# A gather engine that waits for its own slot, and index loads that run ahead of it

## The chip, the cores and the metric

The kernel runs on one core of one Trainium2 chip. The metric is the device time of one launch in microseconds (us). Five engines of the core work side by side, each with its own instruction stream in a fixed order: TensorE (PE in the profile, PEld for its weight loads), VectorE (DVE), ScalarE (ACT), GpSimd (POOL) and SyncE (SP). They meet only at semaphores: an instruction waits until a counter has reached a number, and another instruction or a finished DMA raises it.

## The reference

Four graph layers run one after the other over 12500 nodes with 32 features and 200000 edges, which are sorted by their destination. Each layer normalises its input, and adds what it computes to the running features.

```python
edge_index = jnp.stack([src, dst])
h = jnp.maximum(_layernorm(x, axis=-1), 0.0)
x = x + _L0_gnn_ref(h, edge_index, 3)                 # three times: mean of h[src] over the edges of a dst
h = jnp.maximum(_layernorm(x, axis=-1), 0.0)
x = x + _L1_gnn_ref(h, edge_index, ...)               # tensor product of h[src] with edge data, summed by dst
h = jnp.maximum(_layernorm(x, axis=-1), 0.0)
x = x + _L2_gnn_ref(h, Wq, Wk, Wv, Wo, edge_index)    # attention: q[dst], k[src], v[src], softmax by dst
h = jnp.maximum(_layernorm(x, axis=-1), 0.0)
x = x + _L3_gnn_ref(h, edge_index, ...)               # a small network per edge makes weights for h[src]
```

In all of them a row of a node table is fetched for each edge by its source, something is done with it, and the result is summed into the edge's destination.

## The kernel before, in words

The edges are cut into 524 supertiles (`S`) of 3 times 128 edges. Six passes go over all of them: `prop0`, `prop1` and `prop2` (the three rounds of the first layer), `tp` (the second), `at` (attention) and `cv` (the fourth). Each pass loops 131 times (`NI`) over a body of four supertiles, u = 0 to 3 (`U`), and each u has its own slot of the buffers `idx` (source numbers) and `rows` (fetched table rows). Around that stands a loop over sweeps, which for these inputs runs once.

In a pass, the work on one supertile goes like this.

- SP waits until the slot is free and then loads 384 source numbers into `idx[:, u]` (`load_idx`, L751 to L755). In `prop` the slot is free when PE has used the rows (`scattered`), in `tp` when DVE has multiplied them (`prod_ready`), in `at` and `cv` when DVE has made the message (`msg_ready`). In `tp`, `at` and `cv` SP then loads that supertile's edge data too (`sh`, `feat`, or the query window `qwin`).
- POOL waits for `idx_loaded[u]` and issues three indirect DMAs, each of which gathers 128 rows of the table (L836 to L847). They raise `gathered[u]`.
- ACT makes a one-hot matrix of the edges' destinations (L865 to L882), PE multiplies it with the rows (L1028 in `prop`, L1056 in `tp`, L1097 in `at`, L1184 in `cv`), and DVE adds the sum to the accumulator (L386) or works on the rows before that.

At the start of a pass, DVE finishes the node features, SP writes them out as the table that will be gathered from, and POOL waits for that (`table_ready`). Meanwhile DVE clears the accumulator (L359, or L478 in `at`) and then runs `open_windows` (L346 to L354): three instructions that shift the windows of destinations, the last of which is L352. They raise `window_step`, for which ACT waits before its first one-hot matrix. In `at`, SP waits for `window_step` as well before its first load (L785), because it needs the windows for `qwin`. In the other passes it does not.

Of the kernel before, what the change touches and what calls it, by code (L numbers as in the profile page):

```python
# [30 lines left out]
N, E, D = 12500, 200000, 32  # L31
NB = -(-N // P)
NP = NB * P
W = 64
NACC = NP + W
T = 3
ST = T * P
U = 4
NI = -(-E // (ST * U))
S = NI * U  # L40
EP = S * ST
# [42 lines left out]
def number(itg, u):  # L84

    return itg * U + u


def build(nc, t):
    with ExitStack() as ctx:  # L90
# [3 lines left out]
        def sem(name):  # L94
            return ctx.enter_context(nc.semaphore(name))
# [27 lines left out]
        off = sb("off", [P, S], I32)  # L123
# [5 lines left out]
        idx = sb("idx", [P, U, T], I32)  # L129
# [25 lines left out]
        qwin = sb("qwin", [2 * W, U, 2 * D], BF16)  # L155
# [28 lines left out]
        source = peak[:, SRC0:SRC0 + U * T * 48].rearrange("p (u t f) -> p u t f", u=U, t=T)  # L184
# [27 lines left out]
        def sems(name, *more):  # L212

            p = {k: sem(f"{name}_{k}") for k in
                 ("window_step", "table_ready", "onehot_step", "scattered", "done", "post_ready") + more
                 if not k.endswith("_loaded")}
            for k in ("idx_loaded", "gathered") + tuple(m for m in more if m.endswith("_loaded")):
                p[k] = [sem(f"{name}_{k}{u}") for u in range(U)]
            return p

# [3 lines left out]
        prop = [sems(f"prop{k}", "agg_free") for k in range(3)]  # L224
# [20 lines left out]
        WSTEPS = 3  # L245
# [497 lines left out]
        @block.sync  # L743
        def _(sp):
            sp.dma_start(rel[:, :, :].bitcast(I32), t["dst"]).then_inc(loaded_dst, 16)
            for out_ap, in_ap in loads:
                sp.dma_start(out_ap, in_ap).then_inc(loaded, 16)
            sp.wait_ge(node.sem, marks["n_sweeps"])
            n_sweeps = sp.value_load(n_sweeps_i[0:1, 0:1], min_val=1, max_val=NP // W)

            def load_idx(p, slot_free, itg, it, u):  # L751

                sp.wait_ge(p[slot_free], number(itg, u) + 1)
                sp.dma_start(idx[:, u, :], t["src"][bass.ds(it * U + u, 1)].rearrange("a p t -> (a p) t")
                             ).then_inc(p["idx_loaded"][u], 16)  # L755

            def every_supertile(load):
                with sp.Fori(0, n_sweeps) as w:
                    with sp.Fori(0, NI) as it:
                        for u in range(U):  # L760
                            load(w * NI + it, it, u)

            for k in range(3):
                sp.wait_ge(node.sem, marks[f"prop{k}"])
                sp.dma_start(dram_nodes(tab[k]), flat(H)).then_inc(prop[k]["table_ready"], 16)
                every_supertile(lambda *a: load_idx(prop[k], "scattered", *a))

            sp.wait_ge(node.sem, marks["tp"])
            sp.dma_start(dram_nodes(tab_tp), flat(H)).then_inc(tp["table_ready"], 16)

            def tp_load(itg, it, u):
                load_idx(tp, "prod_ready", itg, it, u)
                sp.dma_start(sh[:, u, :, :], t["sh"][bass.ds(it * U + u, 1)].rearrange("a p t k -> (a p) t k")
                             ).then_inc(tp["sh_loaded"][u], 16)
            every_supertile(tp_load)
# [8 lines left out]
            with sp.Fori(0, n_sweeps) as w:  # L784
                sp.wait_ge(at["window_step"], (w + 1) * WSTEPS)  # L785
                sp.nop(nofuse=True)
                with sp.Fori(0, NI) as it:
                    for u in range(U):
                        load_idx(at, "msg_ready", w * NI + it, it, u)
                        col = sp.value_load(off[0:1, bass.ds(it * U + u, 1)], min_val=0, max_val=NP)  # L790
                        for half, parts_of_q in ((slice(0, W), slice(0, 2 * D)), (slice(W, 2 * W), slice(2 * D, 3 * D))):
                            width = parts_of_q.stop - parts_of_q.start
                            sp.dma_start(qwin[half, u, 0:width], tab_q[bass.ds(col, W), parts_of_q]
                                         ).then_inc(at["qwin_loaded"][u], 16)


            sp.wait_ge(at["done"], 1)
            sp.dma_start(tab_den[:, :], acc[D:2 * D:DH, 0:NP]).then_inc(at["norm_moved"], 16)
            sp.wait_ge(at["norm_moved"], 16)
            sp.dma_start(den[:, :], tab_den.rearrange("h (c k) -> (h c) k", c=P // HEADS)  # L800
                         ).then_inc(at["norm_moved"], 16)
            sp.wait_ge(node.sem, marks["inverse"])
            sp.dma_start(tab_inv.rearrange("h (c k) -> (h c) k", c=P // HEADS), den[:, :]
                         ).then_inc(at["norm_moved"], 16)
            sp.wait_ge(at["norm_moved"], 48)
            for d in range(DH):
                sp.dma_start(peak[d:D:DH, 0:NP], tab_inv[:, :]).then_inc(at["norm_moved"], 16)

            sp.wait_ge(node.sem, marks["cv"])
            sp.dma_start(dram_nodes(tab_cv), flat(H)).then_inc(cv["table_ready"], 16)  # L810

            def cv_load(itg, it, u):
                load_idx(cv, "msg_ready", itg, it, u)
# [4 lines left out]
            every_supertile(cv_load)  # L818

            sp.wait_ge(node.sem, marks["out"])  # L820
            sp.dma_start(dram_nodes(t["out"]), flat(X)).then_inc(stored, 16)
            sp.wait_ge(stored, 16)


        @block.gpsimd
        def _(pool):
            pool.iota(iota[:, :], pattern=[[1, P]], base=0, channel_multiplier=0,
                      allow_small_or_imprecise_dtypes=True).then_inc(iota_ready, 1)
            pool.wait_ge(extremes, 1)
            nc.gpsimd.partition_all_reduce(base[:, :], base[:, :], P, RMAX).then_inc(extremes_all, 1)  # L830
# [3 lines left out]
            for p, source, width in ((prop[0], tab[0], D), (prop[1], tab[1], D), (prop[2], tab[2], D),  # L834
                                     (tp, tab_tp, D), (at, tab_kv, 2 * D), (cv, tab_cv, D)):
                pool.wait_ge(p["table_ready"], 16)  # L836
                with pool.Fori(0, n_sweeps) as w:
                    with pool.Fori(0, NI) as it:
                        for u in range(U):

                            pool.wait_ge(p["idx_loaded"][u], (w * NI + it + 1) * 16)
                            pool.nop(nofuse=True)
                            for j in range(T):
                                pool.indirect_dma_start(  # L844
                                    rows[:, u, j, 0:width], None, source[:, :],
                                    bass.IndirectOffsetOnAxis(ap=idx[:, u, j:j + 1], axis=0)
                                ).then_inc(p["gathered"][u], 16)  # L847
# [467 lines left out]
```

## Time and profile before

| | |
|---|---|
| median of 3 runs | 14382.22 us (14376.38 to 14383.3) |
| span of the profiled execution | 16705.8 us |
| POOL busy in it | 8989.0 us, 54% |
| PE busy | 9379.3 us, 56% |
| ACT busy | 6187.2 us, 37% |
| DVE busy | 5506.3 us, 33% |
| PE's granted clock, all stretches | 1.00 |

The span is that of one execution taken with the profiler, and it is the only time known of that execution: it is 2323.6 us longer than the median of the runs without. So durations of single instructions can be read from the trace, but waits in it have to be checked for whether the runs can have them at all. The shares are means over six passes with different limits.

### The profile page before, as it was taken

Reading aid. Unit: us, or ns where it says so; the run is one execution under the profiler, and the core shown is the slowest. Engines: PE = TensorE matmul, PEld = TensorE weight load, DVE = VectorE, ACT = ScalarE, POOL = GpSimd, SP = SyncE. Lnnn points to the kernel's source line nnn. Section 1 sums busy time; section 2 is a strip of 40 time slices with the busy share of each in tenths; the row PEclk is TensorE's granted clock in tenths of the full one; section 3 lists DMA queues with packets and bytes.
Section 4 is the critical chain, followed back from the end, with each engine's and each line's share of the span. In section 5 each row is a group of like instructions: output and inputs, shape, how many; then the busy total and the mean of one; then the engine's idle time right before and its main releaser. Section 6 shows DMA issues by size and latency. Waiting matters only on the chain.

```text
span 16705.8 us, 245730 instructions
## 1 busy us (share of the span) xinstructions
PE 9379.3 (56%) x45784; PEld 6653.6 (40%) x45784; DVE 5506.3 (33%) x18632; ACT 6187.2 (37%) x19969; POOL 8989.0 (54%) x9439
## 2 busy tenths in 40 slices
PE   1111121111121111137777777888888879999999
PEld 1111121111121111126777676566666655555555
DVE  1000000000000000012222223555555558888886
ACT  2222222222222222222222222666666644444443
POOL 5666656666656666645555552444444435555553
DMA  1000000000000000001101011111111111111111
GB/s 20 11 11 11 11 10 15 11 11 11 11 13 11 11 11 11 11 13 13 13 13 13 13 13 22 18 18 18 18 18 18 18 22 20 19 20 20 19 20 17
DMA packets 1151607, 249.51 MB, mean 15 GB/s; under 512 B 982081, under 2 KB 1125005, under 8 KB 1150381
## 3 DMA queue, kind: packets, MB, share of 16 engines
q0 software_dynamic: 301824, 180.89, 7.1%
q1 hardware_dynamic: 849744, 68.15, 3.6%
q8 instruction: 20, 0.33, 0.0%
q14 instruction: 19, 0.15, 0.0%
HBM read 232.40 MB, written 15.67 MB: 15 GB/s over the span
## 4 chain that ended last, share of the span: by engine, by line
issue 27%; PE 27%; another core or an unknown queue 23%; DVE 8%; ACT 6%; DVEq 4%; POOL 2%; DMA 2%; SPq 1%; ACTq 1%; POOLq 0%
PE psum L1056 6%; PE psum L1123 5%; ACT dist L871 3%; DVE peak L686 3%; POOL rows L844 2%; PE psum L1141 2%; DVEq L372 2%; PE psum L1132 2%; PE psum L1097 2%; PE psum L1149 2%; PE psum L1011 1%; PE psum L1110 1%; PE psum L1113 1%; ACT onehot L881 1%
## 5 line engine op out<-in xcount | busy, mean ns | idle before, releaser
L844 POOL DMA_INDIRECT rows<-tab,idx x4716 | 4450.5, 944 | 2899.8 <-issue 1615.9
L1028 PE MATMUL psum<-onehot,rows 128*33 128x64 f32 x9432 | 1330.6, 312 | 5932.9 <-DMA rows<-tab,idx 3445.5
L1028 PEld LDWEIGHTS psum<-onehot,rows 128*33 128x33 f32 x9432 | 962.7, 167 | 6300.5 <-issue 4353.6
L881 ACT ACTIVATE onehot<-dist,one 128x192 f32<-128x192 f32 (+1 forms) x3144 | 1513.0, 481 | 5016.8 <-remote 3118.5
L386 DVE TENSOR_TENSOR acc<-acc,psum 33x64 f32 (+1 forms) x2620 | 555.1, 212 | 7660.7 <-remote 3991.6
L871 ACT ACTIVATE dist<-iota,rel 128x64 f32<-128x64 f32 x9432 | 2582.4, 338 | 486.5 <-DVE off L352 218.4
L844 POOL DMA_INDIRECT rows<-tab_kv,idx x1572 | 1484.5, 944 | 1927.0 <-DMA idx<-in_src 1581.7
L844 POOL DMA_INDIRECT rows<-tab_cv,idx x1572 | 1485.3, 945 | 1513.1 <-DMA idx<-in_src 1173.3
L844 POOL DMA_INDIRECT rows<-tab_tp,idx x1572 | 1564.6, 995 | 1223.4 <-DMA idx<-in_src 777.0
L1056 PE MATMUL psum<-onehot,peak 128*96 128x64 f32 x9432 | 1728.9, 368 | 461.1 <-issue 391.4
L1056 PEld LDWEIGHTS psum<-onehot,peak 128*96 128x96 f32 x9432 | 1587.6, 275 | 605.0 <-issue 541.4
L1175 PE MATMUL psum<-w,peak 65*128 65x256 f32 x3144 | 1534.7, 661 | 0.3 <-DVE msg L711 0.3
L1175 PEld LDWEIGHTS psum<-w,peak 65*128 65x128 f32 x3144 | 969.0, 328 | 807.7 <-issue 616.6
L695 DVE TENSOR_REDUCE onehot_t<-peak 128x144 f32<-128x1152 f32 x524 | 1164.0, 2221 | 0.0
L432 DVE TENSOR_TENSOR peak<-rows,sh 128x864 f32<-128x864 f32 x524 | 555.1, 1059 | 1583.2 <-remote 915.8
L494 DVE CUSTOM_DVE_ANT_0 psum<-psum,pen 128x384 f32<-128x384 f32 x1048 | 566.8, 583 | 952.1 <-PE psum L1149 811.4
L979 ACT ACTIVATE peak<-psum,b 64x384 f32<-64x384 f32 x524 | 301.4, 575 | 1548.2 <-PE psum L1167 1501.9
L914 ACT ACTIVATE pen<-psum 96x192 f32<-96x192 f32 x524 | 168.8, 322 | 1825.3 <-remote 1281.5
L1167 PE MATMUL psum<-peak,w 32*64 32x384 f32 x1048 | 805.5, 870 | 43.2 <-DMA peak<-in_feat 43.2
L1123 PE MATMUL psum<-mrep,onehot_t 128*128 128x4 f32 x3144 | 754.3, 357 | 104.9 <-issue 97.2
L1123 PEld LDWEIGHTS psum<-mrep,onehot_t 128*128 128x128 f32 x3144 | 708.9, 325 | 136.1 <-issue 116.0
L1149 PE MATMUL psum<-parts_t,pick 12*128 12x384 bf16 x1048 | 427.7, 509 | 253.7 <-ACT parts_t L958 243.5
(143 smaller groups left out, 11460.8 us busy)
## 6 DMA issues: line engine op xcount, KB each, us to landing
rows<-tab,idx POOLq DMA_INDIRECT x4716
idx<-in_src SPq DMA_DIRECT2D x3144, 1.5 KB
rows<-tab_tp,idx POOLq DMA_INDIRECT x1572
rows<-tab_kv,idx POOLq DMA_INDIRECT x1572
peak<-in_feat SPq DMA_DIRECT2D x524, 48.0 KB
rows<-tab_cv,idx POOLq DMA_INDIRECT x1572
sh<-in_sh SPq DMA_DIRECT2D x524, 13.5 KB
qwin<-tab_q SPq DMA_DIRECT2D x524, 8.0 KB
```

Of the source, the lines that this page charges most:

```text
L386: V.tensor_tensor(window, window, psum[0:k, bank + u % 2, 0:W], ALU.add).then_inc(p["agg_free"], 1)
L494: ins = V.tensor_tensor_reduce(psum[:, 1 + k, 0:ST], psum[:, 1 + k, 0:ST], pen[:, u, :], 1.0, FLOOR, ALU.add, ALU.max, mloc[:, u % 2, k:k ...
L695: V.tensor_reduce(red[:, :, :], products.rearrange("p t (g i o) -> p (t g) o i", g=6, o=DH), AX, ALU.add).then_inc(cv["prod_step"], 1)
L844: pool.indirect_dma_start(rows[:, u, j, 0:width], None, source[:, :], bass.IndirectOffsetOnAxis(ap=idx[:, u, j:j + 1], axis=0)).then_inc(p ...
L871: ins = A.activation(dist[:, j * W:(j + 1) * W], iota[:, 0:W], ACT.Square, bias=rel[:, bass.ds(it * U + u, 1), j])
L881: A.activation(out, squares, ACT.Relu, bias=one[:, 0:1], scale=-1.0).then_inc(p["onehot_step"], 1)
L1028: ins = M.matmul(psum[0:D + 1, u % 2, 0:W], rows[:, u, j, 0:D + 1], onehot[:, u, j, 0:W], start=(j == 0), stop=(j == T - 1))
L1056: ins = M.matmul(psum[0:96, s % 2, c * W:(c + 1) * W], prod[:, s % 2, j, c * 96:(c + 1) * 96], onehot[:, s, j, 0:W], start=(j == 0), stop= ...
L1123: ins = M.matmul(psum[:, 6, j * HEADS:(j + 1) * HEADS], onehot_t[:, s, j * P:(j + 1) * P], mrep[:, s % 2, 0:D:DH], start=True, stop=True)
L1149: ins = M.matmul(psum[:, 1 + k, 0:ST], pick[:, k, :], parts_t[:, :], start=True, stop=True)
L1167: M.matmul(psum[0:MLP, 0, 0:ST], w1[:, :], feat[:, s, :], start=True, stop=True).then_inc(cv["hidden_ready"], 1)
L1175: ins = M.matmul(psum[:, 1 + 2 * (s % 2) + j // 2, j % 2 * 256:(j % 2 + 1) * 256], hidden[:, s % 2, j * P:(j + 1) * P], w2[:, :], start=Tr ...
```

## The change

SP no longer waits for a free slot before an index load. It loads `idx` for half of the body, two supertiles, with one DMA; the first two such loads of a pass are issued as soon as the windows are open, and each later one when the last gather that used this half has landed (`gathered` of u = 1 or u = 3). POOL now waits for the free slot itself, before each supertile's gathers, and for the indices only before every second one. In `tp`, `at` and `cv` SP still waits for the free slot before the edge data. The wait for `window_step` ahead of SP's loads, which only `at` had, now stands in all passes, since all use the same loop `every_supertile`.

```diff
-            def load_idx(p, slot_free, itg, it, u):
-                sp.wait_ge(p[slot_free], number(itg, u) + 1)
-                sp.dma_start(idx[:, u, :], t["src"][bass.ds(it * U + u, 1)].rearrange("a p t -> (a p) t")
-                             ).then_inc(p["idx_loaded"][u], 16)
-            def every_supertile(load):
+            def load_idx(p, it, half):
+                sp.dma_start(idx[:, half * UH:(half + 1) * UH, :],
+                             t["src"][bass.ds(it * U + half * UH, UH)].rearrange("a p t -> p a t")
+                             ).then_inc(p["idx_loaded"][half], 16)
+            def every_supertile(p, load=None):
                 with sp.Fori(0, n_sweeps) as w:
-                    with sp.Fori(0, NI) as it:
-                        for u in range(U):
-                            load(w * NI + it, it, u)
+                    sp.wait_ge(p["window_step"], (w + 1) * WSTEPS)
+                    sp.nop(nofuse=True)
+                    for half in range(2):
+                        load_idx(p, 0, half)
+                        if load:
+                            for u in range(half * UH, (half + 1) * UH):
+                                load(w * NI, 0, u)
+                    with sp.Fori(1, NI) as it:
+                        for half in range(2):
+                            sp.wait_ge(p["gathered"][(half + 1) * UH - 1], (w * NI + it) * 16 * T)
+                            sp.nop(nofuse=True)
+                            load_idx(p, it, half)
+                            if load:
+                                for u in range(half * UH, (half + 1) * UH):
+                                    load(w * NI + it, it, u)
...
             def tp_load(itg, it, u):
-                load_idx(tp, "prod_ready", itg, it, u)
+                sp.wait_ge(tp["prod_ready"], number(itg, u) + 1)
                 sp.dma_start(sh[:, u, :, :], ...
...
                         for u in range(U):
-                            pool.wait_ge(p["idx_loaded"][u], (w * NI + it + 1) * 16)
+                            if u % UH == 0:
+                                pool.wait_ge(p["idx_loaded"][u // UH], (w * NI + it + 1) * 16)
+                            pool.wait_ge(p[slot_free], number(w * NI + it, u) + 1)
                             pool.nop(nofuse=True)
```

On SP, at the start of the pass `prop0` and in its loop, the instructions stood like this. The names are tensors, `128x3` is a tile's shape, and a semaphore that is waited for stands in brackets.

```order
L765 DMA tab<-H 128x3136 [waits node]
L758 UNCONDITIONAL_BRANCH
L759 UNCONDITIONAL_BRANCH
L759 ISA
L754 ISA [waits prop0_scattered]
L754 DMA idx<-in_src 128x3
L753 REGISTER_ALU
```

With the change the same place on SP reads as follows.

```order
L778 DMA tab<-H 128x3136 [waits node]
L759 UNCONDITIONAL_BRANCH
L759 ISA
L754 DMA idx<-in_src 128x2x3 [waits prop0_window_step]
L754 DMA idx<-in_src 128x2x3
L767 UNCONDITIONAL_BRANCH
L767 ISA
L754 ISA [waits prop0_gathered1]
L754 DMA idx<-in_src 128x2x3
L754 ISA [waits prop0_gathered3]
L754 DMA idx<-in_src 128x2x3
```

The first loads moved behind `window_step`, and the others from `scattered` to `gathered`.

On POOL, the same pass had one wait ahead of each supertile's three gathers.

```order
L837 UNCONDITIONAL_BRANCH [waits prop0_table_ready]
L838 UNCONDITIONAL_BRANCH
L838 ISA
L844 DMA rows<-tab,idx 128x32 [waits prop0_idx_loaded0]
L844 DMA rows<-tab,idx 128x32 x2
L844 DMA rows<-tab,idx 128x32 [waits prop0_idx_loaded1]
L844 DMA rows<-tab,idx 128x32 x2
```

Now POOL has the free slot's wait ahead of each and the index wait ahead of every second.

```order
L851 UNCONDITIONAL_BRANCH [waits prop0_table_ready]
L852 UNCONDITIONAL_BRANCH
L852 ISA
L857 ISA [waits prop0_idx_loaded0]
L860 DMA rows<-tab,idx 128x32 [waits prop0_scattered]
L860 DMA rows<-tab,idx 128x32 x2
L857 REGISTER_ALU
L860 DMA rows<-tab,idx 128x32 [waits prop0_scattered]
L860 DMA rows<-tab,idx 128x32 x2
L857 REGISTER_ALU [waits prop0_idx_loaded1]
```

What moved is the wait for `scattered`, from SP to POOL; a register instruction came with it.

## Rows read from the trace of the kernel before

**Rows 1.** Head of the page.

```profile
span 16705.8 us, 245730 instructions
```

**Rows 2.** Windows: length; busy PE, PEld, DVE, ACT, POOL; clock, DMA share, GB/s.

```profile
58.00:2454.00 2396.00, 442.12 (x3135) 319.93 (x3136) 121.19 (x525) 670.72 (x2096) 1483.51 (x1572) 1.00 0.09 11
2518.00:4912.00 2394.00, 442.69 (x3138) 320.30 (x3138) 122.11 (x527) 670.80 (x2096) 1483.69 (x1572) 1.00 0.09 11
4974.00:7374.00 2400.00, 442.68 (x3138) 320.31 (x3138) 121.58 (x527) 670.52 (x2096) 1483.28 (x1572) 1.00 0.09 11
7468.00:10167.00 2699.00, 2112.32 (x12528) 1899.98 (x12529) 642.28 (x1046) 789.86 (x2618) 1564.45 (x1572) 1.00 0.10 13
10354.00:13586.00 3232.00, 2794.68 (x14665) 1954.19 (x14666) 1844.65 (x9951) 2041.82 (x6282) 1484.49 (x1572) 1.00 0.12 18
13718.00:16574.00 2856.00, 2703.28 (x7315) 1433.47 (x7316) 2392.18 (x5748) 1307.46 (x4716) 1484.99 (x1572) 1.00 0.15 20
```

**Rows 3.** Timeline of POOL in `prop0`, 1021 to 1032 us: start, length, idle before.

```profile
1028.94 0.94 POOL L844 DMA_INDIRECT rows<-tab,idx  x1 [0.30 <-issue]
1030.19 0.94 POOL L844 DMA_INDIRECT rows<-tab,idx  x1 [0.30 <-issue]
1031.44 0.94 POOL L844 DMA_INDIRECT rows<-tab,idx  x1 [0.30 <-issue]
```

**Rows 4.** Waits of POOL in the three `prop` passes: us in total, times, longest.

```profile
POOL rows L844 <- DMA idx<-in_src: 1283.9, 224, 66.3
```

**Rows 5.** Timeline of all engines in `prop0`, 1028.5 to 1042 us.

```profile
1032.85 0.84 PE L1028 MATMUL psum<-onehot,rows 128*33 128x64 f32 x6 [2.96 <-DMA rows<-tab,idx]
...
1039.21 0.45 ACT L881 ACTIVATE onehot<-dist,one 128x192 f32<-128x192 f32 x1 [7.85 <-remote]
1039.40 0.22 DVE L386 TENSOR_TENSOR acc<-acc,psum 33x64 f32 x1 [9.07 <-remote]
```

**Rows 6.** Timeline at the start of `prop0`, 51 to 75 us.

```profile
58.02 1.29 POOL L844 DMA_INDIRECT rows<-tab,idx  x1 [37.45 <-issue]
...
67.62 0.42 DVE L352 TENSOR_SCALAR off<-start 128x524 int32<-128x524 f32 x1
...
69.75 0.84 PE L1028 MATMUL psum<-onehot,rows 128*33 128x64 f32 x6 [55.12 <-ACT onehot L881]
...
73.81 0.94 POOL L844 DMA_INDIRECT rows<-tab,idx  x1 [0.30 <-issue]
```

**Rows 7.** Timeline at the start of `prop1`, 2511 to 2532 us.

```profile
2518.32 0.94 POOL L844 DMA_INDIRECT rows<-tab,idx  x1 [66.30 <-DMA idx<-in_src]
...
2528.09 0.43 DVE L352 TENSOR_SCALAR off<-start 128x524 int32<-128x524 f32 x1
```

**Rows 8.** Timeline at the start of `prop2`, 4967 to 4990 us.

```profile
4974.19 0.94 POOL L844 DMA_INDIRECT rows<-tab,idx  x1 [64.58 <-issue]
...
4983.58 0.42 DVE L352 TENSOR_SCALAR off<-start 128x524 int32<-128x524 f32 x1
```

**Rows 9.** Timeline at the start of `at`, 10347 to 10357 us.

```profile
10351.16 0.43 DVE L352 TENSOR_SCALAR off<-start 128x524 int32<-128x524 f32 x1
...
10352.08 0.35 SPq L754 DMA_DIRECT2D idx<-in_src  x1
...
10354.45 0.94 POOL L844 DMA_INDIRECT rows<-tab_kv,idx  x1 [195.62 <-DMA idx<-in_src]
```

**Rows 10.** Timeline at the start of `tp`, 7464 to 7478 us.

```profile
7467.74 0.42 DVE L352 TENSOR_SCALAR off<-start 128x524 int32<-128x524 f32 x1
7467.88 1.10 POOL L844 DMA_INDIRECT rows<-tab_tp,idx  x1 [97.06 <-DMA idx<-in_src]
...
7473.01 1.11 DVE L432 TENSOR_TENSOR peak<-rows,sh 128x864 f32<-128x864 f32 x1 [4.84 <-DMA rows<-tab_tp,idx]
```

**Rows 11.** Timeline at the start of `cv`, 13714 to 13724 us.

```profile
13717.65 0.47 DVE L352 TENSOR_SCALAR off<-start 128x524 int32<-128x524 f32 x1
13717.66 0.94 POOL L844 DMA_INDIRECT rows<-tab_cv,idx  x1 [147.36 <-DMA idx<-in_src]
```

More of the change, by code:

```diff
@@ L38 @@
 U = 4
+UH = U // 2
 NI = -(-E // (ST * U))
@@ L216, in sems @@
                  if not k.endswith("_loaded")}
-            for k in ("idx_loaded", "gathered") + tuple(m for m in more if m.endswith("_loaded")):
+            p["idx_loaded"] = [sem(f"{name}_idx_loaded{h}") for h in range(2)]
+            for k in ("gathered",) + tuple(m for m in more if m.endswith("_loaded")):
                 p[k] = [sem(f"{name}_{k}{u}") for u in range(U)]
@@ L765, in _ @@
                 sp.dma_start(dram_nodes(tab[k]), flat(H)).then_inc(prop[k]["table_ready"], 16)
-                every_supertile(lambda *a: load_idx(prop[k], "scattered", *a))
+                every_supertile(prop[k])
             sp.wait_ge(node.sem, marks["tp"])
@@ L771, in tp_load @@
             def tp_load(itg, it, u):
-                load_idx(tp, "prod_ready", itg, it, u)
+                sp.wait_ge(tp["prod_ready"], number(itg, u) + 1)
                 sp.dma_start(sh[:, u, :, :], t["sh"][bass.ds(it * U + u, 1)].rearrange("a p t k -> (a p) t k")
                              ).then_inc(tp["sh_loaded"][u], 16)
-            every_supertile(tp_load)
+            every_supertile(tp, tp_load)
             sp.wait_ge(node.sem, marks["q_zero"])
@@ L783, in _, with at_load @@
             sp.wait_ge(at["q_stored"], 32)
-            with sp.Fori(0, n_sweeps) as w:
-                sp.wait_ge(at["window_step"], (w + 1) * WSTEPS)
+            def at_load(itg, it, u):
+                sp.wait_ge(at["msg_ready"], number(itg, u) + 1)
                 sp.nop(nofuse=True)
[L787 to L794, printed above, removed]
+                col = sp.value_load(off[0:1, bass.ds(it * U + u, 1)], min_val=0, max_val=NP)
+                for half, parts_of_q in ((slice(0, W), slice(0, 2 * D)), (slice(W, 2 * W), slice(2 * D, 3 * D))):
+                    width = parts_of_q.stop - parts_of_q.start
+                    sp.dma_start(qwin[half, u, 0:width], tab_q[bass.ds(col, W), parts_of_q]
+                                 ).then_inc(at["qwin_loaded"][u], 16)
+            every_supertile(at, at_load)
             sp.wait_ge(at["done"], 1)
@@ L812, in cv_load @@
             def cv_load(itg, it, u):
-                load_idx(cv, "msg_ready", itg, it, u)
+                sp.wait_ge(cv["msg_ready"], number(itg, u) + 1)
                 sp.dma_start(sh[:, u, :, 0:4], t["attr4"][bass.ds(it * U + u, 1)].rearrange("a p t k -> (a p) t k")
@@ L817, in cv_load @@
                              ).then_inc(cv["feat_loaded"][u], 16)
-            every_supertile(cv_load)
+            every_supertile(cv, cv_load)
             sp.wait_ge(node.sem, marks["out"])
@@ L833, in _ @@
             n_sweeps = pool.value_load(n_sweeps_i[0:1, 0:1], min_val=1, max_val=NP // W)
-            for p, source, width in ((prop[0], tab[0], D), (prop[1], tab[1], D), (prop[2], tab[2], D),
-                                     (tp, tab_tp, D), (at, tab_kv, 2 * D), (cv, tab_cv, D)):
+            for p, source, width, slot_free in (
+                    (prop[0], tab[0], D, "scattered"), (prop[1], tab[1], D, "scattered"),
+                    (prop[2], tab[2], D, "scattered"), (tp, tab_tp, D, "prod_ready"),
+                    (at, tab_kv, 2 * D, "msg_ready"), (cv, tab_cv, D, "msg_ready")):
                 pool.wait_ge(p["table_ready"], 16)
```

## The prediction

> **What bounds the kernel now.** The first thing to read is the span beside the median. The profiled execution took 16705.8 us [rows 1], the runs 14382.22. It is 2323.6 us longer, so something in the trace is not in the runs, and I first look for what.
>
> The windows by pass [rows 2] come next. In each of the three `prop` passes POOL is busy for some 1483 us of 2396, and PE for 442. POOL's own busy time is not the measure of its pace, though. In the timeline of POOL [rows 3] each gather is shown as 0.94 us, but they start 1.25 us apart, with 0.30 us of idle time "until issue" between them. Every third of them has a semaphore wait ahead of it, and the step is 1.25 us there too. So a `prop` pass cannot be shorter than 1572 x 1.25 = 1965 us, and no other engine comes near that. The three windows sum to 7190 us. The 1295 us above 3 x 1965 are gaps, and the waits of POOL [rows 4] name them: 224 waits for `idx`, 1283.9 us, one of which (66.3) is the change of pass.
>
> What do these gaps come from? In [rows 5] PE's matmuls of 1032.85 end at 1033.69. ACT and DVE wait for just that, and both wake at 1039.2, 5.5 us late; the releaser is given as "remote", so no record explains it. SP waits for the same counter, so `idx` is late, and so is POOL. Are such late counters in the runs? If I set every pass to what bounds it (`prop` 1965 each, `tp` at most PE's busy 2112 of 2699, `at` 2795 of 3232, `cv` 2703 of 2856 [rows 2]), the span falls by 1295 + 587 + 437 + 153 = 2472 to 14234. The median is 148 us above that floor. So nearly all of it is the profiler's, and of the 1295 us of gaps in `prop` at most 148, or 11%, can exist in the runs. The Trainium skill (NOTIFIC — the notification-queue block, section 7.1) says that the block that takes the records holds its producers back inside rather than lose a record. By that rule such stalls belong to profiling alone, which agrees with the sum; no run here shows the block itself.
>
> So in the runs `prop` is bound by POOL's pace of gathers, and `tp`, `at`, `cv` mostly by PE, busy 78%, 86% and 95% even in the stretched windows.
>
> **The change part by part.** *Index latency out of the slot's round.* A slot's round before: from the first gather to its consumer 5.13 us (7467.88 to 7473.01 [rows 10]), PE 0.84 [rows 5], then semaphore, SP, index DMA, POOL. The last piece stands alone at the start of `at` [rows 9], where SP already waits for the windows: L352 ends at 10351.59, the DMA issues at 10352.08, the gather starts at 10354.45, 2.86 in all. Together 8.83 us, while four slots need POOL for 12 x 1.25 = 15.0. So the latency that is taken away lay under 6.2 us of slack. In `prop0` the 13th gather, the first one to use a slot again, starts at 73.81 with the ordinary 0.30 before it [rows 6]: POOL did not wait even at the start. Gain: nothing. It would be up to 2.86 us a time where a slot comes back later than that slack.
>
> *Index loads by halves, released by `gathered`.* A half is free when u = 1 has landed. POOL then has two more supertiles, 7.5 us, and the reload needs the landing (5.13 - 3.75 = 1.38) and 2.86, 4.24 in all. Slack 3.3 us, so nothing. 1572 index DMAs fewer are worth nothing on SP, which only waits. The Trainium skill (DMA: Bandwidth & Descriptors, "Rules for kernel authors") tells us to coalesce small transfers. By that rule the halves would gain; in the sum they don't, since no engine waits for them in a round.
>
> *The slot wait on POOL.* What is queued behind it is POOL's next gather, which needs that slot anyway. The added instructions are per body of four supertiles four waits for the slot, less two for the indices, with some register work. Before shows one wait per supertile at no cost [rows 3]; the upper bound is the 0.30 gap once more for each of the two added waits, 131 x 2 x 3 passes x 0.30 = 236 us. I take 0, by the row: a wait that is met early does not show in the step.
>
> *Edge data.* In `tp`, `at`, `cv` SP still waits for the slot and then loads, but now behind the wait for `gathered` of an earlier supertile. That landed two to three steps before. Nothing, and PE covers it.
>
> *The wait for `window_step`.* This is the part that shows. Before, SP's first loads in `prop` went out right behind the table, and POOL gathered four supertiles while DVE was still clearing the accumulator. Now SP waits for L352 first, and POOL's first gather comes 2.86 us behind its end, as it does in `at`. The shift of the first gather, pass by pass: `prop0` 68.04 + 2.86 - 58.02 = 12.88 [rows 6]; `prop1` 2528.52 + 2.86 - 2518.32 = 13.06 [rows 7]; `prop2` 4984.00 + 2.86 - 4974.19 = 12.67 [rows 8]; `tp` 7468.16 + 2.86 - 7467.88 = 3.14 [rows 10]; `cv` 13718.12 + 2.86 - 13717.66 = 3.32 [rows 11]; `at` 0, it had that wait. In `prop` POOL gathers without a break from the first gather on, so the end of the pass moves as its start does. In `tp` and `cv` the first consumer moves with the gathers and the edge data. Sum 45.1 us.
>
> The lower bound: if POOL's pace did not set the end of `prop`, only PE's start would count. Before it was 69.75 [rows 6]; now 70.90 + 5.13 = 76.03, 6.3 later. Three of these with 3.14 and 3.32 make 25 us. I take 45, since by [rows 2] no engine but POOL can fill a `prop` pass. Against the profiled execution's own span the same 45 us stand beside up to 223 waits that each get up to 2.86 us shorter (638 us), so the profiled span may well fall while the runs rise. The forecast is 14382 + 45 = 14427 us.
>
> **The rivals.** *A, forecast:* the start of each pass is later and the rest is hidden, 14427, with an own range of 14411 to 14432.
>
> *B, no change that can be told.* 0.2%, about 29 us, is what a measurement can tell. The shift is partly swallowed: it counts only for PE, or a slightly better fit in a round gives some back. The lower bound of 25 us falls in here. 14353 to 14411.
>
> *C, faster, the other side.* The late counters are partly real, and POOL, no longer waiting for SP and the index DMA behind each, saves 2.86 us each time. With a share s of the 223 waits it gains 638 s. It evens out at s = 0.07, and gains 0.2% from (45 + 29) / 638 = 0.12. The sum above allows 0.11 if all else ran at its floor. At 0.15 the time is 14382 + 45 - 96 = 14331. For it: the waits are many and the change is aimed at them. Against: the floor leaves no room. The coalescing rule named above would end here as well.
>
> *D, slower by more.* POOL's added waits and register work do show in the step of the gathers, at half the bound: 14427 + 118 = 14545. For it: POOL is the bound for 5900 us, so 0.1 us per supertile is 157. Against: [rows 3].
>
> **How the numbers follow.** A 0.58, B 0.22, C 0.13, D 0.07. Slower by over 0.2% are A and D, 0.65; B is "same"; C is faster. The range of 14350 to 14500 holds A, B, the mild half of C and the mild half of D, and leaves out 0.1 or so at the far ends.
>
> **What would show it.** In the profile after, POOL's first gather should start 2.9 us behind the end of the off<-start instruction in every pass, so 13 us later than before within `prop`. The index loads should number 1572. POOL's step should stay 1.25 us; 1.3 or more would be D. PE's first matmul in `prop` should come 6 us later, and PE should then follow the gathers instead of using up four slots in a burst. The forecast is wrong if the runs gain though the first gathers are late: then the waits of [rows 4] were partly real. It is also wrong if the starts do not move, or if a pass ends at the same distance from its windows as before.

## The result, and the profile after

The changed kernel takes 14571.45 us (median of 4, 14567.08 to 14577.15), the kernel before 14380.47 on the same chip: 1.0133 times as long, 95% interval 1.0119 to 1.0147. That is 191 us slower. The forecast was 14427, with a range up to 14500: the sign was right, the size far too small.

The profile after is not stretched as the one before was [rows 1]: its execution took 14574.31 us.

```profile
span 14572.2 us, 245391 instructions
PE 9275.3 (64%) x45784; PEld 6614.5 (45%) x45784; DVE 5516.1 (38%) x18632; ACT 6215.7 (43%) x19969; POOL 9083.8 (62%) x9439
```

The windows by pass, from the first to the last gather of each, with the same columns as [rows 2]:

```profile
70.00:2032.00 1962.00, 441.08 (x3132) 320.21 (x3132) 111.66 (x522) 668.27 (x2090) 1482.71 (x1572) 1.00 0.11 14
2112.00:4073.00 1961.00, 441.06 (x3132) 320.22 (x3132) 111.68 (x522) 668.00 (x2089) 1482.15 (x1572) 1.00 0.11 14
4152.00:6113.00 1961.00, 441.07 (x3132) 320.22 (x3132) 111.70 (x522) 667.97 (x2089) 1482.19 (x1572) 1.00 0.11 14
6216.00:8360.00 2144.00, 2022.93 (x12514) 1859.35 (x12514) 639.09 (x1041) 793.43 (x2607) 1665.02 (x1572) 1.00 0.13 16
8552.00:11436.00 2884.00, 2765.89 (x14592) 1941.60 (x14592) 1851.01 (x9887) 2057.93 (x6260) 1481.13 (x1571) 1.00 0.13 20
11589.00:14431.00 2842.00, 2693.64 (x7288) 1428.02 (x7289) 2376.24 (x5725) 1302.73 (x4700) 1481.38 (x1571) 1.00 0.15 20
```

The `prop` passes are what I took them for: 1572 gathers at 1.25 us, without a gap. One number stands out. POOL is busy 1665 us in `tp` and 1481 to 1483 in every other pass, for the same 1572 gathers. The profile before had this sign already, and the prediction passed over it: 1564 us in `tp`, 1483 to 1485 elsewhere [rows 2].

At the start of `prop0`, in the timeline (without the rows of ACT, PEld and the later gathers), answering to [rows 6]:

```profile
65.55 1.79 DVE L352 TENSOR_TENSOR rel<-start,dst 128x1572 f32<-128x1572 f32 x1
67.26 0.42 DVE L354 TENSOR_SCALAR off<-start 128x524 int32<-128x524 f32 x1
67.77 19.70 SPq L754 DMA_DIRECT2D idx<-in_src  x4
...
70.50 1.29 POOL L860 DMA_INDIRECT rows<-tab,idx  x1 [50.26 <-DMA idx<-in_src]
...
76.04 0.84 PE L1044 MATMUL psum<-onehot,rows 128*33 128x64 f32 x6 [61.29 <-DMA rows<-tab,idx]
```

The first gather comes 2.82 us behind the end of L354 (L352 before), 12.5 us later than in [rows 6], and PE's first matmul at 76.04 (I had worked out 76.03).

A later profile of the kernel before is not stretched either. It is that of experiment e15, in which the kernel before has one unused tile more and takes the same time (14384.16 against 14384.08 us, ratio 1.0000, 0.9991 to 1.0009); I use it as the profile of before from here on. The instructions of POOL by tile, of the kernel after (shortest, median and longest in ns, then the first and the last start in us):

```profile
L860 POOL DMA_INDIRECT rows<-tab,idx x4716: 938/944/1295, 70.5 to 6112.9; - x197
L860 POOL DMA_INDIRECT rows<-tab_tp,idx x1572: 940/944/1834, 6216.2 to 8359.8; - x197
L860 POOL DMA_INDIRECT rows<-tab_kv,idx x1572: 938/944/974, 8551.9 to 11436.4; - x197
L860 POOL DMA_INDIRECT rows<-tab_cv,idx x1572: 938/944/995, 11589.2 to 14431.4; - x197
```

The same of e15, whose span is 14381.4 us:

```profile
L845 POOL DMA_INDIRECT rows<-tab,idx x4716: 940/944/1933, 58.0 to 6078.1; - x197
L845 POOL DMA_INDIRECT rows<-tab_tp,idx x1572: 940/944/1826, 6179.1 to 8195.8; - x197
L845 POOL DMA_INDIRECT rows<-tab_kv,idx x1572: 938/944/1032, 8388.3 to 11251.1; - x197
L845 POOL DMA_INDIRECT rows<-tab_cv,idx x1572: 938/944/1030, 11397.7 to 14243.6; - x197
```

So the 190.8 us between the two spans can be read off stretch by stretch, in us. Each stretch runs from the start of one gather to the start of another:

| stretch | before (e15) | after | difference |
|---|---|---|---|
| to the last gather of the three `prop` passes | 6078.1 | 6112.9 | +34.8 |
| from there to the first gather of `tp` | 101.0 | 103.3 | +2.3 |
| gathers of `tp` | 2016.7 | 2143.6 | **+126.9** |
| to the first gather of `at` | 192.5 | 192.1 | -0.4 |
| gathers of `at` | 2862.8 | 2884.5 | **+21.7** |
| to the first gather of `cv` | 146.6 | 152.8 | +6.2 |
| gathers of `cv` | 2845.9 | 2842.2 | -3.7 |
| to the end | 137.8 | 140.8 | +3.0 |

The later starts are there, 34.8 + 2.3 + 6.2 = 43.3 us, about as forecast. What I missed is 126.9 us in `tp` and 21.7 in `at`.

**What happens in `tp`.** In the timeline of the changed kernel (POOL's gathers and DVE's multiply alone; brackets: idle before, and what ended it):

```profile
7304.97 1.11 DVE L434 TENSOR_TENSOR peak<-rows,sh 128x864 f32<-128x864 f32 x1 [2.46 <-DMA rows<-tab_tp,idx]
7304.99 0.94 POOL L860 DMA_INDIRECT rows<-tab_tp,idx  x1 [0.30 <-issue]
...
7306.24 0.94 POOL L860 DMA_INDIRECT rows<-tab_tp,idx  x1 [0.30 <-issue]
...
7307.49 0.95 POOL L860 DMA_INDIRECT rows<-tab_tp,idx  x1 [0.30 <-issue]
7308.65 1.06 DVE L434 TENSOR_TENSOR peak<-rows,sh 128x864 f32<-128x864 f32 x1 [2.44 <-DMA rows<-tab_tp,idx]
7308.74 1.79 POOL L860 DMA_INDIRECT rows<-tab_tp,idx  x1 [0.30 <-issue]
...
7310.83 0.94 POOL L860 DMA_INDIRECT rows<-tab_tp,idx  x1 [0.30 <-issue]
```

Look at the two pairs of rows. In the first, multiply and gather start within 0.02 us of each other, and the gather takes its usual 0.94. In the second the multiply is 0.09 us ahead, and the gather takes 1.79: it ends 0.82 us behind the end of the multiply. The next gather starts 2.09 instead of 1.25 us later. Over all gathers of `tp` I find one rule: a gather that starts at least 0.045 us behind the start of this multiply, and before its end, ends no sooner than some 0.82 us behind that end. One that starts earlier, as in the first pair, keeps its 0.94, and the multiply is longer by up to 0.07 us instead. 217 of the 1572 are held by over 0.4 us.

And it is no accident that the two meet. The multiply waits for the rows, and starts a median of 2.46 us behind the start of the third gather of its supertile; the second gather after that one starts 2 x 1.248 = 2.50 us behind it. The two race within tens of nanoseconds, supertile by supertile. Each loss costs 0.84 us: POOL's extra busy time is 1665.7 - 1482.4 = 183 us, and 183 + 1571 x 1.248 is the length of `tp`, 2143.6. So `tp` is bound by POOL, at 4.10 us per supertile, above PE's 3.855. The waits of DVE in `tp` say the same (us in total, times, longest), after:

```profile
DVE peak L434 <- DMA rows<-tab_tp,idx: 1353.1, 478, 7.6
...
DVE peak L434 <- PE psum L1072: 150.7, 44, 3.6
```

and before (e15), where PE sets the pace:

```profile
DVE peak L433 <- PE psum L1057: 1199.0, 454, 2.7
...
DVE peak L433 <- DMA rows<-tab_tp,idx: 182.5, 68, 4.8
```

There the timeline of `tp` shows why it is not held up:

```profile
7303.12 0.94 POOL L845 DMA_INDIRECT rows<-tab_tp,idx  x1 [0.30 <-issue]
7304.37 0.94 POOL L845 DMA_INDIRECT rows<-tab_tp,idx  x1 [0.31 <-issue]
...
7304.80 1.06 DVE L433 TENSOR_TENSOR peak<-rows,sh 128x864 f32<-128x864 f32 x1 [2.66 <-PE psum L1057]
...
7305.62 1.05 POOL L845 DMA_INDIRECT rows<-tab_tp,idx  x1 [0.30 <-issue]
```

The rows are there, the multiply waits for PE, 3.03 us behind its third gather, between two gather starts. By the same rule it holds the gather behind it only a little: 1.05 us, 0.11 more, once per supertile, and 3.745 + 0.11 is PE's 3.855. That is a steady state. In e15 `tp` enters it behind 18 supertiles without a held gather, in which PE falls behind by some 0.5 us, and stays in it for 453 multiplies in a row.

The Trainium skill has a mechanism of this kind (SBUF — State Buffer, "SBUF: two separate sides" and "Who interferes with whom"): GpSimd shares a pair of SBUF ports with VectorE, an instruction of VectorE with two SBUF inputs contends with one of GpSimd that reads SBUF, and the one that comes second blocks until the other is done. The multiply reads `rows` and `sh`, both in SBUF, and the trace agrees, 1.79 instead of 0.94 us. That a gather counts as such a GpSimd instruction, by reading its row numbers from `idx`, is my reading: that page of the Trainium skill also tells of a probe in which a `tensor_tensor` did not stall a DMA, and no run here looks at the ports. I had not drawn on it.

**What happens in `at`.** Here it is DVE that is held. The gathers no longer go by way of SP, and start a median of 0.75 us behind the message that frees the slot (9504.17 + 0.26 to 9505.17 below), 2.56 us in e15. In the timeline of after (what frees a slot, the gathers, the copies and PE's use of them):

```profile
9504.17 0.26 DVE L561 TENSOR_TENSOR msg<-rows,msg 128x96 f32<-128x96 f32 x1 [0.17 <-ACT msg L967]
...
9505.17 0.94 POOL L860 DMA_INDIRECT rows<-tab_kv,idx  x1 [1.93 <-DVE msg L561]
...
9506.42 0.94 POOL L860 DMA_INDIRECT rows<-tab_kv,idx  x1 [0.30 <-issue]
...
9506.85 0.52 DVE L507 COPY mrep<-mloc 64x32 f32<-64x32 f32 x2
...
9507.43 1.44 PE L1139 MATMUL psum<-mrep,onehot_t 128*128 128x4 f32 x6
```

The row of the copies stands for two. The first takes its usual 0.17 us; the second starts 0.61 us into the second gather and is held to its end (9507.37 and 9507.36). PE's matmuls, which need `mrep`, begin 0.06 us later. The mean of the copies rises from 200 ns (e15) to 232, or 33 us over all 1048. All of this is PE's path, in a pass that PE bounds (busy 2766 of 2884 us).

### The profile page after: what moved, and what is told of

The parts are those of the page before. It is cut to its first block, busy times and chain, and to the rows that moved or that the text cites. A ratio compares the mean times of both kernels' runs of the same rounds, so it can differ in the third digit from the quotient of the medians.

```text
span 14572.2 us, 245391 instructions
## 1 busy us (share of the span) xinstructions
PE 9275.3 (64%) x45784; PEld 6614.5 (45%) x45784; DVE 5516.1 (38%) x18632; ACT 6215.7 (43%) x19969; POOL 9083.8 (62%) x9439
## 3 DMA queue, kind: packets, MB, share of 16 engines
q0 software_dynamic: 301824, 180.89, 8.2%
## 4 chain that ended last, share of the span: by engine, by line
POOL 36%; issue 30%; PE 16%; DVE 11%; DVEq 4%; DMA 1%; ACT 1%; POOLq 1%; SPq 0%; ACTq 0%
POOL rows L860 36%; PE psum L1139 4%; DVE peak L688 3%; PE psum L1157 2%; PE psum L1165 2%; PE psum L1027 2%; PE psum L1113 1%; DVE psum L496 1%; DVEq L374 1%; PE psum L1148 1%; DVEq L378 1%; PE psum L1126 1%; PE psum L1129 1%; DVE peak L669 1%; DVE peak L683 1%
## 5 line engine op out<-in xcount | busy, mean ns | idle before, releaser
L860 POOL DMA_INDIRECT rows<-tab_cv,idx x1572 | 1482.4, 943 | 1512.6 <-DVE msg L713 1025.9
L860 POOL DMA_INDIRECT rows<-tab_tp,idx x1572 | 1665.7, 1060 | 581.2 <-issue 447.4
L1072 PE MATMUL psum<-onehot,peak 128*96 128x64 f32 x9432 | 1646.6, 370 | 170.5 <-DVE peak L434 170.0
L1072 PEld LDWEIGHTS psum<-onehot,peak 128*96 128x96 f32 x9432 | 1548.9, 278 | 273.6 <-issue 184.6
L1200 PEld LDWEIGHTS psum<-onehot,msg 128*32 128x32 f32 x3144 | 318.2, 164 | 526.1 <-DVE acc L388 411.5
```

The source lines that it names most:

```text
L860: pool.indirect_dma_start(rows[:, u, j, 0:width], None, source[:, :], bass.IndirectOffsetOnAxis(ap=idx[:, u, j:j + 1], axis=0)).then_inc(p ...
L1072: ins = M.matmul(psum[0:96, s % 2, c * W:(c + 1) * W], prod[:, s % 2, j, c * 96:(c + 1) * 96], onehot[:, s, j, 0:W], start=(j == 0), stop= ...
```

## Experiments

The theory before them (T) put the missing 146 us into `tp` by the held gathers; the rival (R) spread it over `at` and `cv`. The time of both kernels differs between comparisons, so each ratio is to the kernel before in its own comparison.

**Where the loss is: e1, e2, e3, and another profile of before, e0.**

e1 and e3 share one edit, with another list; e3 has all passes but `tp` in it.

```
+OLD = ('tp',)
...
+                if p["name"] in OLD:
+                    with sp.Fori(0, n_sweeps) as w:
...
+                                load_one(p, slot_free, w * NI + it, it, u)
...
+                            if p["name"] in OLD:
+                                pool.wait_ge(p["idx_loaded"][u], (w * NI + it + 1) * 16)
+                            else:
...
```

e1 expected: 

> The changed kernel, with the tp pass alone as before (SP waits for each slot and loads one supertile's indices, POOL waits for indices only, no wait for the windows). Theory T (the loss of 146 us beyond the later starts sits in tp: there POOL has become the bound, and the DVE multiply on line 434, which now starts just ahead of a gather, holds that gather up for some 0.83 us, 212 times): tp returns from 2143.6 us to PE's pace of 3.86 us, 2023 us, so 14571 - 120 - 3 = 14448, and 14422 if all of the 146 us is in tp. Rival R (the loss is spread over at and cv, where POOL's own wait for a slot adds to each round): 14568, only the later start of tp given back.

e3 expected: 

> The complement: the kernel before, with the change in the tp pass alone. Theory T: 14380 + 120 + 3 = 14503, up to 14380 + 146 + 3 = 14529. Rival R: 14383.

e2 takes SP's wait for the windows out of all passes but `at`:

```
-                    sp.wait_ge(p["window_step"], (w + 1) * WSTEPS)
-                    sp.nop(nofuse=True)
+                    if p is at:
+                        sp.wait_ge(p["window_step"], (w + 1) * WSTEPS)
+                        sp.nop(nofuse=True)
                     for half in range(2):
+                        sp.wait_ge(p[slot_free], number(w * NI, (half + 1) * UH - 1) + 1)
                         load_idx(p, 0, half)
```

e2 expected: 

> The changed kernel without SP's wait for the windows in the passes other than at; the first two index loads of a pass wait for the slots instead, as before the change. If the later starts cost what I worked out (12.9 + 13.1 + 12.7 in prop, 3.1 in tp, 3.3 in cv), 14571 - 45 = 14526. If only PE's start counts, 14571 - 25 = 14546. If the starts cost nothing, 14571.

e0 expected: 

> The kernel before, for another profile. If the stretch of its first profile comes by chance, this one may show the passes undisturbed: prop near 1962 each, and theory T then expects tp near 2030, at near 2885 and cv near 2842, as after the change. If the stretch belongs to this kernel whenever it is profiled, the span is again near 16700.

Measured: before 14539.47 us here, 159 more than in the first comparison. e1 14601.86 (1.0044, 1.0031 to 1.0057), e3 14664.57 (1.0087, 1.0073 to 1.0101), e2 14683.07 (1.0098, 1.0084 to 1.0112), e0 one run of 14589.99. By their times these miss every number that I wrote down, since `tp` itself is not fixed: from first to last gather it took 2225.7 us in e0, 2185 in e1, 2288 in e3 and 2299 in e2, all of them bound by POOL with held gathers, in the old form too. Set against before in the same comparison, T does better: the change in `tp` alone costs 14664.57 - 14539.47 = 125 us, where T had 123 to 149, and all of the change but that costs 62, where T had 68. The cost of `tp` is less sure than its interval looks, since both forms scatter: the two profiles, of one run each, are 67 us apart, 63 of them in `tp`. R falls by e3: it had expected 3 us. Outside `tp` e2 takes 14683.1 - 2298.8 = 12384.3 us and after 14572.2 - 2143.6 = 12428.6: the start term is 44.3 us, against 45.1 worked out. e0 is not stretched, so the stretch of the first profile [rows 1] came by chance and not with this kernel.

**Taking the race away: e7, e8, with the changed kernel again (e4) and `at` alone (e5).** e7 is the changed kernel and e8 the kernel before, each with

```
+        pause = sb("pause", [P, U * 1, 64])
...
                 dve.wait_ge(tp["scattered"], g - 1 + U)
+                for r in range(1):
+                    V.memset(pause[:, u * 1 + r, :], 0.0)
                 V.tensor_tensor(prod[:, u % 2, :, :].rearrange("p t (j f) -> p t j f", j=SHK),
```

e5 has the edit of e1 with all passes but `at` in the list; e4 has none.

e4 expected: 

> The changed kernel itself, unedited, for a comparison on the same chip as the others: in the first four experiments the kernel before took 14539 us and not 14380. Theory T (what tp takes hangs on how many gathers start just behind the multiply of line 434, and the change raises that number): it stands some 190 us above before in this call, as in the first comparison. If the 146 us belonged to one chip only, it stands some 66 us above before (the later starts, 44, and at, 22).

e7 expected: 

> The changed kernel with one instruction more in tp: a memset of 128x64 on DVE ahead of the multiply of line 434, so that the multiply starts some 0.1 us later, behind the start of the next gather instead of just ahead of it. Theory T: hardly any gather is held up any more, tp runs at PE's pace of 3.86 us (2020 us), and the time is 12364 (all but tp in the second profile of before) + 66 (later starts and at) + 2020 = 14450, though an instruction was added. Rival L (tp is late because rows land late for the multiply, and the held gathers are a by-product): each multiply ends 0.1 us later, 0 to 52 us more than the changed kernel.

e8 expected: 

> The kernel before with the same memset ahead of the multiply in tp. Theory T: tp at PE's pace here too, 12364 + 2020 = 14384, and no higher than that on a chip where before takes 14539. Rival L: before, or up to 52 us more.

e5 expected: 

> The kernel before, with the change in the at pass alone. Theory T2 (in at POOL now gathers as soon as the slot is free, 2 to 3 us earlier than by way of SP, and its gathers then hold up DVE's copies into mrep, for which PE waits): at takes 2884 instead of 2862 us, so 22 us more than before in the same call; mean of the copies into mrep 0.23 instead of 0.20 us. But tp's own scatter of some 30 us lies on top. If nothing in at changed: no difference, and 0.20.

Measured, with before at 14382.86: e4 14503.21 (14460.97 to 14510.69; 1.0075, 1.0062 to 1.0089), e7 14429.11 (1.0032, 1.0020 to 1.0044), e8 14366.20 (0.9988, 0.9979 to 0.9997), e5 14403.45 (1.0014, 1.0005 to 1.0023). One memset of 0.11 us more per supertile takes 74 us off the changed kernel: `tp` falls from 2077.5 to 2017.7 us, and only 18 gathers are held over 0.4 us instead of 136. (In the profile `cv` is 16 us shorter too, and `at` 10 us longer.) Rival L, which expected up to 52 us more, falls. e4 shows the scatter of the changed form: 120 us above before here, 191 the first time. e5 costs 20.6 us, and its copies into `mrep` take a mean of 232 ns, 199 in e0: T2 as expected. e8 gained 17 us where `tp` had nothing to give (2015.1 us); its `cv` took 2828 us instead of 2844, which T had not foreseen.

**The starts, the copies, and the landing of the rows: e9 to e12.** e9 joins the edits of e2 and e7. e10 adds that POOL, in `at`, also waits for a transpose of PE that ends behind the message:

```
                             pool.wait_ge(p[slot_free], number(w * NI + it, u) + 1)
+                            if p is at:
+                                pool.wait_ge(at["turned"], number(w * NI + it, u) + 1)
...
-                        act.wait_ge(at["turned"], g + 1)
+                        act.wait_ge(at["turned"], g + 2)
...
+            pe.sem_inc(at["turned"], 1)
```

e11 is the changed kernel with a second load of the same indices, into a tile that nothing reads; e12 is the changed kernel.

```
                              ).then_inc(tp["sh_loaded"][u], 16)
+                sp.dma_start(spare[:, u, :], t["src"][bass.ds(it * U + u, 1)].rearrange("a p t -> (a p) t")
+                             ).then_inc(tp["sh_loaded"][u], 16)
...
-                dve.wait_ge(tp["sh_loaded"][u], (itg + 1) * 16)
+                dve.wait_ge(tp["sh_loaded"][u], (itg + 1) * 32)
```

e9 expected: 

> The changed kernel with the memset ahead of the multiply in tp and, besides, without SP's wait for the windows in the passes other than at. The starts alone are worked on: 45 us less than the changed kernel with the memset (14429), 14385. If the later starts are hidden, 14429.

e10 expected: 

> As the one ahead of it, and in at POOL also waits for PE's transpose of the supertile before the one that it gathers (line 1157), which ends some 0.4 us behind the message that frees the slot. The second gather then starts some 0.1 us ahead of DVE's copies into mrep instead of 0.5 us. Theory T2 (a copy that starts in the second half of a gather is held to the gather's end, and PE waits for the copies): the mean of the copies falls from 0.23 to about 0.18 us, and at from 2884 to some 2860 us, so 20 to 25 us less than the one ahead, about 14363, though POOL waits longer for every slot. Rival (at lost its 22 us by something else, such as the later loads of the windows of q): no gain, or a loss by the later gathers.

e11 expected: 

> The changed kernel with one useless load more per supertile in tp: SP loads the supertile's indices once more into a spare tile behind the load of sh. Theory T3 (how many gathers are held hangs on tens of nanoseconds in the landing of the rows; the change moved SP's transfers out of the way of the rows, which then land sooner, just ahead of the next gather's start): with the extra traffic rows land later, fewer gathers are held, and the time falls below that of the changed kernel in this call, by 20 us or more, though the kernel does more. Rival (the traffic of SP does not matter for it): the same, or slower.

e12 expected: 

> The changed kernel unedited, to compare the three others with on the same chip: between 14500 and 14740, as its held gathers in tp have it on this chip; all that is not tp as in its first profile.

Measured, with before at 14382.82: e9 14422.50 (14391 to 14435; 1.0024, 1.0014 to 1.0033), e10 14383.19 (14346 to 14394; 0.9995, 0.9986 to 1.0004), e11 14516.45 (1.0092, 1.0077 to 1.0108), e12 14561.58 (1.0120, 1.0105 to 1.0136).

e9 missed its 14385: with one memset the multiply starts 2.54 us behind its third gather here, only just behind 2.50, so 114 gathers were still held and `tp` took 2059.8 us. Its starts are as before (first gather at 57.3 us). e10 gained 39 us over e9, where I had expected 20 to 25: `at` fell from 2877.9 to 2838.0 us, below the kernel before, though POOL waits longer for each slot. The mean of the copies fell from 226 to 176 ns, as T2 has it. The kernel before has 200, so some are held there too, which leaves `at` room to fall below it. In e10's timeline of `at` the copies start 0.11 us into a gather and are not held:

```profile
9503.34 0.94 POOL L867 DMA_INDIRECT rows<-tab_kv,idx  x1 [2.57 <-PE psum L1165]
...
9504.59 0.94 POOL L867 DMA_INDIRECT rows<-tab_kv,idx  x1 [0.31 <-issue]
...
9504.70 0.36 DVE L510 COPY mrep<-mloc 64x32 f32<-64x32 f32 x2
...
9505.16 1.44 PE L1147 MATMUL psum<-mrep,onehot_t 128*128 128x4 f32 x6
```

e11 does more and takes 45 us less than e12. The gathers of `tp`, grouped (busy, mean ns | idle before), of e12:

```profile
L860 POOL DMA_INDIRECT rows<-tab_tp,idx x1572 | 1669.7, 1062 | 581.3 <-issue 445.5
```

and of e11:

```profile
L863 POOL DMA_INDIRECT rows<-tab_tp,idx x1572 | 1600.9, 1018 | 581.0 <-issue 449.7
```

The 69 us that POOL is busy less are the 69 us that `tp` is shorter (2147.4 and 2078.6). The time fell as T3 expected, but about half of it for another reason. The multiply of u = 0 moved from 2.49 to 2.60 us behind its third gather, and of the 44 held gathers that had stood right behind it none was left. Its rows landed only 0.02 us later, though. The other 0.09 us lie between the landing and the multiply (0.13 us in e12, 0.22 in e11), where the trace shows one register instruction of DVE more, which came with the edited wait. What is left for T3 are u = 1 and u = 2: rows landed 0.02 and 0.05 us later there, and held gathers fell from 122 to 79. At u = 3 the landing did not move, and held gathers went from 55 to 59. So e11 shows once more that tens of nanoseconds decide how many gathers are held; that SP's transfers set the landing it supports, and does not settle.

**All cures at once, and what was still open: e13 to e15.** e14 is e7 with two memsets, e13 is e10 with two, e15 is the kernel before with the tile `pause` and no memset.

e14 expected: 

> The changed kernel with two memsets of 128x64 ahead of the multiply in tp (0.11 us each), so that it starts some 2.65 us behind the start of its third gather, well behind the 2.50 us at which the gather after next starts. Theory T: tp at PE's pace in every run, 2018 us, and the time 14430, with little scatter. If something else than the order of the two starts held tp up, two memsets cost 60 us more than one.

e13 expected: 

> All three cures on the changed kernel: two memsets in tp, no wait for the windows outside at, and POOL's wait for the transpose in at. If the three are all of the loss, tp takes 2018 instead of the 2048 us of the version with one memset (14383, profile 14372), so 14345 to 14353, 30 to 38 us below the kernel before. If not, 14383 or more.

e15 expected: 

> The kernel before with only the tile of 128x4x64 allocated that the memset writes, and no memset. If the 17 us come from the place of the tiles: cv again 2828 instead of 2844 us, 14366 where before takes 14383. If they come from the memset: no difference.

Measured, with before at 14384.08: e14 14433.87 (14431.43 to 14434.70; 1.0035, 1.0021 to 1.0049), e13 14345.29 (14344.37 to 14347.29; 0.9974, 0.9964 to 0.9984), e15 14384.16. With two memsets `tp` runs at PE's pace (2015.5 and 2014.6 us, 2 gathers held over 0.4 us) and the scatter is gone. e13 is the version that beats both: 39 us below before, by interval 0.2 to 0.4%. In the profiles of e13 and e15, 25 us of that are in `at` and 2 in `tp`, and 19 in `cv`, which no theory here explains; some 7 are lost elsewhere. e15 settles that the place of the tile gave e8 nothing; why the memset in `tp` makes `cv` 14 to 20 us shorter (2826 to 2828 us in all six kernels with it, 2842 to 2846 in the other profiles that are not stretched) stays open: no instruction of `cv` has a mean duration that differs by over 4 ns (e4 against e7, e15 against e8).

## Why the prediction went wrong

Over the profiles `tp` obeys one sum: 1571 steps of 1.248 us, and 0.84 us for each held gather. It comes within 4 us in the last five rows; the first two, at PE's pace, add 0.11 us for most supertiles. (All in us. The times behind the third gather, the held gathers and the packets are worked out from all rows of a trace; `tp` is that of the profiled run, the time is the median, and e0 has one run alone.)

| kernel | form of `tp` | multiply behind its third gather, median | gathers held over 0.4 us | `tp` | time |
|---|---|---|---|---|---|
| e15 | old | 3.03 (waits for PE) | 8 | 2016.8 | 14384 |
| e14 | new, two memsets | 3.10 (waits for PE) | 2 | 2015.5 | 14434 |
| e4 | new | 2.49 | 136 | 2077.5 | 14503 |
| after | new | 2.46 | 217 | 2143.6 | 14571 |
| e1 | old | 2.45 | 268 | 2185.1 | 14602 |
| e0 | old | 2.44 | 315 | 2225.6 | 14590 |
| e3 | new | 2.41 | 394 | 2288.4 | 14665 |

**What bounds the kernel.** Right that the late counters of [rows 5] are not in the runs: the later profiles of before (e0, e15) do not have them, and the `prop` passes take 1962 us there. That fits the rule on the notification block which the prediction took from the Trainium skill; what made that one execution late, no run shows. Wrong was the use of the floor. I set `tp` to "at most PE's busy 2112" (it takes 2016.8 in e15) and went on as if PE bounded it. In e15 it does, but with 3.855 against POOL's 3.745 us per supertile: a cover of 0.11 us, which 0.13 held gathers per supertile use up. I never set the two side by side.

**Slot wait on POOL, taken as 0.** This is one step that failed. The reason given, that a wait met early does not show in POOL's step, holds: the step stayed 1.25 us in `prop`, and rival D is out, although its 14545 lies nearest to the time. But in `at` the edit moves the gathers from 2.56 to 0.75 us behind the message, and they hold DVE's copies, for which PE waits: 21.7 us (20.6 in e5). I asked what waits behind POOL's wait, and not what runs beside POOL's work at the new moment.

**Edge data and index loads by halves, taken as 0, "PE covers it".** This is the other, and the larger, as far as is known. No engine waits for them, as forecast. They changed when SP's packets move: between 0.75 and 2.0 us behind a third gather some 131 of them start per supertile in e0 and 18 in e3. Rows land 0.02 to 0.035 us sooner, so the multiply does too (2.44 and 2.41 us in the same comparison), it starts just ahead of a gather more often (394 held instead of 315), and `tp` costs more: 127 us in the first comparison, 125 by the times of e3, 63 by the profiles of e0 and e3. That held gathers are this loss is shown, by e7 and e14. That the sooner landing comes from SP's packets, and not from another part of the change in `tp`, is argued from the packets alone; no run separates them, so which of the zeros let it in stays open.

**Start shift, 45.1.** Right: 12.5 + 12.7 + 11.9 in `prop` (38.6 forecast), 2.3 in `tp` (3.1), 6.2 into `cv` (3.3), 45.6 together, less 2.3 that the `prop` loops gave back; e2 has 44.3. My lower bound of 25, in which only PE's start would count, is out.

**The rivals.** B and C fall by the time, which is 191 us higher, and A by its zeros; its starts came true. The range ended at 14500, because its upper end was built from the one unknown on POOL that I had named; the changed form gave 14503 to 14571 in three comparisons with the one kernel, by how many gathers were held in each, and 14434 with nearly none.

## What to carry to other kernels

When an edit lets an engine start sooner, look at what the neighbours do at the new moment, above all POOL's gathers against DVE's instructions with SBUF operands, and not only at who waits for whom. Where two events of one loop stand a whole number of an engine's steps apart (2.46 against 2 x 1.248 us here), tens of nanoseconds decide; two cheap instructions that move one of them out of reach brought the pass from 2078 to 2147 us down to 2016. And a bound with a cover of 3% is no cover: set the pace of the second engine beside that of the first before calling a pass bound.

## What the runs showed of the hardware

A gather of 0.94 us that starts while the 128x864 multiply of two SBUF tiles runs ends some 0.82 us behind the multiply's end (1.79 us at 0.09 us behind its start, 1.05 at 0.82 behind). The edge is sharp: in the profiles without a memset, gathers up to 0.043 us behind the multiply's start were free, and those from 0.046 on were held. With one memset ahead of the multiply (e7, e9, e10) the edge lay at some 0.005 us. The other way round, a copy of 64x32 from SBUF to SBUF was held only if it began 0.51 to 0.71 us into a gather, and then to the gather's end; copies that began in its first 0.5 us took 0.17 to 0.21 (after, e15). So the gather did not bar DVE for its whole length. That is narrower than the Trainium skill (SBUF — State Buffer, "SBUF: two separate sides"), by which the holder keeps the pair for the whole instruction.

Where the transfers were faster, the kernel was slower. The packets of the gathers took 7.1% of the DMA engines' time in e0 and e3, 8.2% in after and e12, 9.1% in e4 and 9.2% in e15, for the same 301824 packets and 180.89 MB. Where they were quickest, before took 14539 us, and elsewhere 14380 to 14384. It fits the theory, since quick rows reach the multiply just ahead of the next gather's start (2.44 us in e0, 2.49 in e4), but no run changed the pace of the transfers alone.
